# An adaLN block on one core: its opening stage is dealt out anew among VectorE, ScalarE, GpSimd and TensorE

**Profiler page.** The page is one execution under the profiler, slowest core; times in us unless marked ns, Lnnn a source line. Parts: engine busy times, 40 slices in busy tenths (PEclk is TensorE's granted clock), DMA queues, the critical chain, the costliest instruction groups (busy, mean ns, idle before and its releaser), DMA issues.

```text
span 90.3 us, 1405 instructions
## 1 busy us (share of the span) xinstructions
PE 82.7 (92%) x461; PEld 69.9 (77%) x461; DVE 72.4 (80%) x185; ACT 50.1 (55%) x97; POOL 21.2 (24%) x37
## 2 busy tenths in 40 slices
PE   3989719999999999999999999999999999999950
PEld 3749318898888887877778799988887788999950
DVE  4057699945999999999958397985999999998670
ACT  2200826659999997959904143288977667700000
POOL 3012794430456415300031200346300000000000
PEclk9999555899999999999999999999999999999999
DMA  1699999999600000000000000000000000003341
GB/s 40 134 356 395 380 389 386 404 411 363 200 9 0 0 0 4 0 0 0 7 0 0 0 0 0 0 0 0 0 7 0 0 4 0 0 0 116 123 174 59
DMA packets 5307, 8.95 MB, mean 99 GB/s; under 512 B 818, under 2 KB 2738, under 8 KB 5300
## 3 DMA queue, kind: packets, MB, share of 16 engines
q1 hardware_dynamic: 4720, 8.78, 27.1%
q10 hardware_dynamic: 580, 0.07, 0.5%
HBM read 7.81 MB, written 1.05 MB: 98 GB/s over the span
## 4 chain that ended last, share of the span: by engine, by line
PE 51%; DVE 29%; DMA 7%; issue 4%; ACT 2%; POOL 2%; SPq 1%; DVEq 0%
PE bank L944 23%; PE bank L911 8%; DMA x<-x_in 7%; PE bank L986 6%; PE bank L993 5%; PE bank L907 5%; DVE hm_lo L437 5%; DVE xn L426 3%; DVE stats L411 2%; PE bank L759 2%; PE bank L900 2%; DVE ks L512 2%; DVE hm_hi L433 2%; DVE kc L509 2%; POOL rstd L686 2%
## 5 line engine op out<-in xcount | busy, mean ns | idle before, releaser
L944 PE MATMUL bank<-hm_hi,w12q 128*128 128x512 f32 (+1 forms) x52 | 14.8, 365 | 0.0
L944 PE MATMUL bank<-hm_lo,w12q 128*128 128x512 f32 (+1 forms) x52 | 14.4, 358 | 0.0
L686 POOL TENSOR_TENSOR rstd<-var_eps,minus_half 128x2 f32<-128x2 f32 x8 | 5.6, 697 | 28.5 <-DVE neg_mean L418 28.5
L281 ACT ACTIVATE hm<-bank,mod,scale 128x256 f32<-128x256 f32 x16 | 8.2, 563 | 7.4 <-PE bank L759 4.3
L986 PE MATMUL bank<-w3q,hid_hi 128*128 128x256 f32 x48 | 10.7, 283 | 0.0
L944 PEld LDWEIGHTS bank<-hm_lo,w12q 128*128 128x128 f32 x52 | 9.2, 187 | 1.6
L944 PEld LDWEIGHTS bank<-hm_hi,w12q 128*128 128x128 f32 x52 | 9.0, 188 | 1.4
L386 ACT ACTIVATE sig<-bank 128x512 f32<-128x512 f32 (+1 forms) x12 | 7.1, 594 | 5.1 <-PE bank L944 5.0
L993 PE MATMUL bank<-w3q,hid_lo 128*128 128x256 f32 x40 | 9.9, 283 | 0.0
L986 PEld LDWEIGHTS bank<-w3q,hid_hi 128*128 128x128 f32 x48 | 8.7, 192 | 0.0
L379 ACT ACTIVATE hid_hi<-hid 128x512 fp32r<-128x512 f32 (+1 forms) x12 | 7.6, 633 | 2.0 <-DVE hid L642 1.9
(11 more groups left out here) (107 smaller groups left out, 173.8 us busy)
## 6 DMA issues: line engine op xcount, KB each, us to landing
w<-w_t SPq DMA_DIRECT2D x2, 704.0 KB, 10.6
wm<-wmod SPq DMA_DIRECT2D x1, 768.0 KB, 12.2
out<-x SPq DMA_DIRECT2D x3, 256.0 KB, 2.1
w<-w_t SPq DMA_DIRECT2D x1, 640.0 KB, 12.3
x<-x_in SPq DMA_DIRECT2D x2, 256.0 KB, 5.4
wm<-wmod SPq DMA_DIRECT2D x1, 512.0 KB, 5.6
w_in<-w_in_t SPq DMA_DIRECT2D x1, 512.0 KB, 7.3
x<-x_in SPq DMA_DIRECT2D x1, 512.0 KB, 8.2
```

Of the source, the lines that this page charges most:

```text
L281: nc.scalar.activation(hm[:, k, pair_cols(i)], turn_bank[layer][i][:, k * 2 * P:(k + 1) * 2 * P], ACT.Identity, bias=mod[:, shift_c, k:k + ...
L686: nc.gpsimd.tensor_tensor(rstd[:, layer, pair], var_eps[:, layer, pair], minus_half[:, :], ALU.pow).then_inc(rstd_ready, 1)
L944: last = nc.tensor.matmul(up_bank[n % 3][m][:, cs], w12q[:, k, c0[m]:c0[m] + P], t[:, k, h * N + cs.start:h * N + cs.stop], start=(i == 0 ...
```

**Timings so far.**

| what | value |
|---|---|
| median of 3 runs | 92.34 us (91.95 to 92.41) |
| profiled execution | 92.23 us, of which the span is 90.3 us |
| TensorE busy | 82.7 us, 92% of the span |
| VectorE busy | 72.4 us, 80% |
| ScalarE busy | 50.1 us, 55% |
| GpSimd busy | 21.2 us, 24% |
| granted clock, 9.0 to 13.9 us | 0.55 of full |
| granted clock, 13.9 to 16.0 us | 0.50 of full |
| chain that ended last | PE 51%, DVE 29%, DMA 7% |

**Computes.**

```python
mod = (silu(c) @ wmod).reshape(1, 6, 1, 256)      # c: 1 x 256
sa, ca, ga, sb, cb, gb = ...                      # the six parts; ga, gb get a least size of 0.25
h = layernorm(x) * (1 + ca) + sa                  # x: 1024 x 256
Q, K, V = split(h @ W_in.T + b_in)                # 3 x 256 columns
Q, K = rope(Q, 128), rope(K, 128)
A = sum over tokens of (K / norm(K)) * V          # 256 numbers
x = x + ga * ((A * Q) @ W_out.T + b_out + h)
h = layernorm(x) * (1 + cb) + sb
quantize(w) = clip(round(w / mean(abs(w))), -1, 1)
x = x + gb * ((sigmoid(h @ quantize(w1).T) * (h @ quantize(w2).T)) @ quantize(w3).T)
```

**Patch.** The high part of the key and value weights moves from ScalarE to VectorE, the low parts (key, value, query, bias row) from GpSimd to VectorE. Normalisation of token pairs 2 and 3 moves from ScalarE to VectorE. The modulation weights `CA` and `SA` are loaded apart, and key weights come ahead of the second pair of tokens. A dummy product stands before each of the first four modulation columns. `abs_sums(0)`, `gamma(0)` and `threshold(0)` move to later places. The waits ahead of the product for `SB` are not touched.

```diff
-KEEP_WARM = 4
+KEEP_WARM = 5
 # sync: loads
-            sp.dma_start(wm[:, :, 0:GA * D], wmv[:, :, 0:GA * D]).then_inc(wm_a_loaded, 16)
+            for v in (CA, SA):
+                sp.dma_start(wm[:, :, v * D:(v + 1) * D], wmv[:, :, v * D:(v + 1) * D]).then_inc(wm_a_loaded[v], 16)
+            sp.dma_start(w_in[:, :, 0:2 * D], wv[:, :, 0:2 * D]).then_inc(w_kv_loaded, 16)
             sp.dma_start(x[:, 2:4, :], xv[:, 2:4, :]).then_inc(x_loaded[1], 16)
-            sp.dma_start(w_in[:, :, 0:2 * D], wv[:, :, 0:2 * D]).then_inc(w_kv_loaded, 16)
 # scalar
-            act.wait_ge(w_kv_loaded, 16)
-            nc.scalar.activation(w_hi[:, :, 0:2 * D], w_in[:, :, 0:2 * D], ACT.Identity).then_inc(w_hi_ready, 1)
-            abs_sums(0)
-            norm_apply(0, 2)
-            norm_apply(0, 3)
-            modulate(0, 2)
             for t in range(TILES):
...
                 if t == 1:
+                    modulate(0, 2)
+                if t == 2:
                     modulate(0, 3)
+                    abs_sums(0)
...
-                if t == 2:
+                if t == 4:
                     signs(0)
 # vector
             norm_apply(0, 0)
-            dve.wait_ge(x_loaded[1], 16)
-            norm_stats(0, 1)
-            dve.wait_ge(mod_summed, 1)
+
+            def w_hi_part(cs):
+                nc.vector.tensor_copy(w_hi[:, :, cs], w_in[:, :, cs]).then_inc(w_hi_ready, 1)
+
+            def w_lo_part(k, cs, n):
+                dve.wait_ge(w_hi_ready, n)
+                nc.vector.tensor_tensor(w_lo[:, k, cs], w_in[:, k, cs], w_hi[:, k, cs].bitcast(F32), ALU.subtract
+                                        ).then_inc(w_lo_ready, 1)
+
+            dve.wait_ge(w_kv_loaded, 16)
+            w_hi_part(slice(0, 2 * D))
+            dve.wait_ge(mod_summed, 2)
             nc.vector.tensor_scalar(scale1[:, :], misc_cols(CA, GA), 1.0, None, ALU.add).then_inc(mod_a_ready, 1)
             nc.vector.tensor_copy(mod[:, SA, :], misc_cols(SA, CA)).then_inc(mod_a_ready, 1)
+            w_lo_part(0, slice(0, 2 * D), 1)
+            dve.wait_ge(x_loaded[1], 16)
+            norm_sums(0, 1)
+            high_hm(0, 0)
+            norm_moments(0, 1)
+            low_hm(0, 0)
             norm_apply(0, 1)
-            split_hm(0, 0)
+            w_lo_part(1, slice(0, 2 * D), 1)
+            dve.wait_ge(brow_hi_ready, 1)
+            nc.vector.tensor_tensor(brow_r[32:33, :], brow[32:33, :], brow_r[32:33, :].bitcast(F32), ALU.subtract
+                                    ).then_inc(brow_lo_ready, 1)
             dve.wait_ge(x_loaded[2], 16)
             norm_stats(0, 2)
             split_hm(0, 1)
+            norm_apply(0, 2)
             norm_stats(0, 3)
-            threshold(0)
-            dve.wait_ge(mod_summed, 2)
+            dve.wait_ge(mod_summed, 3)
...
+            rope_k(0)
+            norm_apply(0, 3)
             split_hm(0, 2)
+            dve.wait_ge(w_q_loaded, 16)
+            w_hi_part(slice(2 * D, 3 * D))
+            split_hm(0, 3)
+            for k in range(KC):
+                w_lo_part(k, slice(2 * D, 3 * D), 2)
+            times_v(0)
+            sum_kv(0)
+            rope_k(1)
+            times_v(1)
+            sum_kv(1)
             dve.wait_ge(ident_loaded, 16)
             for k in range(KC):
                 nc.vector.tensor_scalar(gate_at[:, k, :], ...)
-            rope_k(0)
-            dve.wait_ge(w_q_loaded, 16)
-            nc.vector.tensor_copy(w_hi[:, :, 2 * D:], w_in[:, :, 2 * D:]).then_inc(w_hi_ready, 1)
-            split_hm(0, 3)
-            times_v(0)
-            sum_kv(0)
+            threshold(0)
             quantise(0, 0, 1)
-            rope_k(1)
-            times_v(1)
-            sum_kv(1)
             rope_k(2)
 # tensor
             def mod_columns(v0, v1, busy=None):
                 for m in range(v0 * KC, v1 * KC):
+                    if busy is not None:
+                        keep_warm(busy, 1)
...
-            mod_columns(SA, GA)
+            for v in (CA, SA):
+                pe.wait_ge(wm_a_loaded[v], 16)
+                mod_columns(v, v + 1, busy=bank[6])
             turn(0, 0, first=True)
             keep_warm(bank[6], KEEP_WARM)
-            turn(0, 1)
-            kv_tiles(0, 1)
+            kv_tiles(0, 1, turn_next=1)
             pe.wait_ge(wm_ga_loaded, 16)
             pe.wait_ge(mod_a_ready, 2)
             mod_columns(GA, SB)
-            gamma(0)
+            kv_tiles(2)
             turn(0, 2)
-            kv_tiles(2)
+            kv_tiles(3)
             turn(0, 3)
             pe.wait_ge(rows_src_ready, 1)
             spread(bank[6][:, D:2 * D], 1).then_inc(rows_spread, 1)
-            kv_tiles(3)
             kv_tiles(4)
+            pe.wait_ge(mod_ga_ready, 1)
+            gamma(0)
             pe.wait_ge(hm_ready, KC * PAIRS)
             spread(bank[3][:, 0:D], 2).then_inc(rows_spread, 1)
             kv_tiles(5)
```

More of the change, by code:

```diff
@@ L165, in adaln_block @@
             sem("c_loaded"), sem("ident_loaded"), sem("bcol_loaded"), sem("brow_loaded"))
-        wm_a_loaded, wm_ga_loaded, wm_b_loaded = sem("wm_a_loaded"), sem("wm_ga_loaded"), sem("wm_b_loaded")
+        wm_a_loaded = {SA: sem("wm_sa_loaded"), CA: sem("wm_ca_loaded")}
+        wm_ga_loaded, wm_b_loaded = sem("wm_ga_loaded"), sem("wm_b_loaded")
         w_kv_loaded, w_q_loaded, w_out_loaded = sem("w_kv_loaded"), sem("w_q_loaded"), sem("w_out_loaded")
@@ L262, in _ @@
             act.dma_start(c[:, :], c_cols).then_inc(c_loaded, 16)
+            act.wait_ge(brow_zeroed, 1)
+            for r in (0, 32):
+                act.dma_start(brow[r:r + 1, :], b_in[:, 0:2 * D]).then_inc(brow_loaded, 16)
             act.dma_start(ident[:, :], ident_in).then_inc(ident_loaded, 16)
@@ L266, in _ @@
             nc.scalar.activation(sig_c[:, :], c[:, :], ACT.Sigmoid).then_inc(sig_c_ready, 1)
-            act.wait_ge(brow_zeroed, 1)
-            for r in (0, 32):
-                act.dma_start(brow[r:r + 1, :], b_in[:, 0:2 * D]).then_inc(brow_loaded, 16)
+            act.wait_ge(brow_loaded, 32)
+            nc.scalar.activation(brow_r[:, :], brow[:, :], ACT.Identity).then_inc(brow_hi_ready, 1)
             act.dma_start(bq[:, :], b_q_cols).then_inc(bcol_loaded, 16)
@@ L283, in modulate, with norm_apply @@
                                          ).then_inc(hm_ready, 1)
[L286 to L290, removed]
+            def norm_apply(i):
+                act.wait_ge(norm_ready, PAIRS + i + 1)
+                act.wait_ge(xn_ready, TILES + 2 * i)
                 for t in (2 * i, 2 * i + 1):
-                    nc.scalar.activation(xn[:, t, :], src[:, t, :], ACT.Identity, bias=neg_mean_rstd[:, layer, t:t + 1],
-                                         scale=rstd[:, layer, t:t + 1]).then_inc(xn_ready, 1)
-            act.wait_ge(w_kv_loaded, 16)
-            nc.scalar.activation(w_hi[:, :, 0:2 * D], w_in[:, :, 0:2 * D], ACT.Identity).then_inc(w_hi_ready, 1)
+                    nc.scalar.activation(xn[:, t, :], x1[:, t, :], ACT.Identity, bias=neg_mean_rstd[:, 1, t:t + 1],
+                                         scale=rstd[:, 1, t:t + 1]).then_inc(xn_ready, 1)
             act.wait_ge(mod_a_ready, 2)
             modulate(0, 0)
-            act.wait_ge(brow_loaded, 32)
-            nc.scalar.activation(brow_r[:, :], brow[:, :], ACT.Identity).then_inc(brow_hi_ready, 1)
             modulate(0, 1)
@@ L338, in _ @@
                     nc.scalar.activation(g2_r[:, :], bank[6][0:33, D:2 * D], ACT.Identity).then_inc(g2_hi_ready, 1)
-                if t == 2:
+                if t == 4:
                     signs(0)
-                if t == 4:
                     spread_rows(2, bank[3][:, 0:D], 2)
@@ L367, in _ @@
             signs(2)
-            norm_apply(1, 0)
+            norm_apply(0)
             act.wait_ge(mod_b_ready, 3)
@@ L387, in _ @@
                 if n == 0:
-                    norm_apply(1, 2)
+                    norm_apply(2)
                 if n == 3:
@@ L404, in _, with norm_sums, norm_moments @@
                 nc.vector.memset(two_rows[r:r + 1, :].bitcast(F32), 1.0).then_inc(selector_set, 1)
-            def norm_stats(layer, i):
+            def norm_sums(layer, i):
                 src = (x, x1)[layer]
-                n = layer * TILES + 2 * i
                 for t in (2 * i, 2 * i + 1):
                     nc.vector.bn_stats(stats[:, layer, t, :], src[:, t, :]).then_inc(stats_ready, 1)
+            def norm_moments(layer, i):
+                n = layer * TILES + 2 * i
                 for m, t in enumerate((2 * i, 2 * i + 1)):
@@ L419, in norm_stats @@
                                         -1.0, None, ALU.mult).then_inc(var_ready, 1)
+            def norm_stats(layer, i):
+                norm_sums(layer, i)
+                norm_moments(layer, i)
             def norm_apply(layer, i):
@@ L427, in norm_apply, with high_hm, low_hm @@
                                             rstd[:, layer, t:t + 1], ALU.subtract, ALU.mult).then_inc(xn_ready, 1)
-            def split_hm(layer, i):
```

(32 more changed lines are left out.)

**Effect.** The kernel now needs 8.2% more time.

With the change the kernel took 101.09 us (median of 4 runs, 99.98 to 103.29) against 92.38 us before (4 runs, 91.95 to 92.92): 1.0821 times as long, 95% interval 1.0725 to 1.0917. The profiled execution took 102.17 us with a span of 100.4 us. It is one of the two longer of the four executions; the other two took 99.98 and 100.01 us, with spans of 98.1 us, and the ratio is taken from these.

The account below looks back on a forecast made before the run. VectorE's list was taken to bound the kernel up to 40.80 us, TensorE from there. A start about 2.6 us late, up to 1.5 us of clock and up to 1 us gain, not summed explicitly, gave 95.0 us, range 92.9 to 96.9.

Parts of the forecast that it names:

- Slower, because of the threshold: Threshold behind two rotations and sums on VectorE: ready at 29 to 29.8 us, product for SB about 2.6 us late; slower 0.85.
- The clock, "up to 1.5 us more": TensorE behind its stop: an idle stretch of 2 to 3 us may halve the clock for the next tiles, up to 1.5 us.
- around a like gap: Kernel before, earlier on TensorE: clock said to be at 0.50 around a gap like the 2 to 3 us idle stretch forecast.
- GpSimd's burden on VectorE comes off: VectorE: two normalisations (2.89 against 0.73 us) and two low parts (about 1 us each) no longer stretched; some 4 us back.
- "A gain of up to 1 us" from the rest: VectorE up to 40.80 us: some 4 us back, about 5.2 us new work, 3.5 us idle to hold the difference.
- VectorE's list alone set the pace: Up to 40.80 us, where TensorE starts the output product, VectorE's list was taken to set the pace.
- sparse feeding of TensorE from 20 to 28 us: Rival in the early-threshold experiment: sparse feeding halves the clock whatever the threshold does; time above 97 us; no chance given.
- VectorE's added work is the cost: Rival in the early-threshold experiment: TensorE waits as long elsewhere, time above 96 us with a full clock; no chance given.

**Why the prediction was right in its cause and wrong in its size.**

**The main cause.** The first threshold, a small VectorE instruction, was moved behind two rotations and sums, while TensorE still waits for it ahead of the modulation product for SB. In the profiled execution TensorE stopped for 2.94 us, that product started 3.8 us late (30.99 us against 27.18 us), and the clock of TensorE fell to half from 31.3 to 45.0 us. Moving the threshold alone back to an earlier place in the changed kernel brought it to 92.16 us, level with 92.27 us before. Filling the stop with 13 dummy products kept the full clock and gave 95.27 us. Moving the threshold late in the kernel before, with the quantisation and the mean magnitude's product that go with it, made that 100.16 us; the whole change took 101.09 us.

**Slower, because of the threshold: right.** The forecast counted 20.2 us of VectorE work between the landing of the key weights and the threshold, put the threshold near 29.8 us with 0.8 us of idle time, and let TensorE start 2.6 us late. In the profiled execution the threshold came at 30.69 us and the start was 3.8 us late. VectorE took up the key weights at 8.30 us, 0.4 us sooner than counted, and worked for 20.5 us, so the count was good. The idle time was 1.9 us: 0.91 us for the modulation products of CA and SA, 0.59 us for the inverse deviation of pair 1, and 0.41 us for the modulated pair 3. Part of the miss belongs to that execution: in the trace with the stop filled, with the same work ahead of it, the threshold came at 30.1 us and the product for SB at 30.4 us, 3.2 us late. There the late start alone cost 3.0 us (95.27 against 92.27 us).

**The clock, "up to 1.5 us more": the step that failed.** The forecast named the fall of the clock, but sized it for the next tiles only, 1.5 us at most, which at half speed is a stretch of about 3 us. In the profiled execution it lasted through two key tiles, three groups of modulation products and the first query part, from 31.3 to 45.0 us. With the stop filled the kernel took 95.27 us, with the stop idle 100.0 us in the executions that the ratio is taken from: the clock cost 4.7 us. In the profiled execution, which took 102.17 us, the stretch from the product for SB to the output product grew by 6.3 us. This term is why 101.09 us lies above the forecast range of 92.9 to 96.9 us. That the run with the full clock, 95.27 us, is so near the forecast of 95.0 us is partly luck: the forecast doesn't say how much of the clock's cost and of the gain from the rest of the change is in the 95.0 us, and its late start was too small.

The forecast took the clock of the kernel before, at half "around a like gap", for its model. The trace of before shows that it fell there ahead of the gap. Its stretches, and TensorE at the end of the gap:

```profile
6.00:9.00 3.00, 2.47 (x21) 2.13 (x20) 1.93 (x10) 0.00 (x0) 0.89 (x2) 1.00 1.02 378
9.00:10.00 1.00, 1.00 (x6) 0.86 (x5) 0.46 (x5) 0.56 (x1) 0.55 (x1) 0.73 1.06 390
10.00:11.00 1.00, 0.79 (x2) 0.07 (x1) 0.82 (x2) 1.00 (x3) 0.76 (x3) 0.50 1.06 370
...
16.00:17.00 1.00, 1.00 (x5) 0.78 (x5) 0.97 (x4) 0.66 (x2) 0.63 (x1) 0.86 1.03 398
```

```profile
13.12 1.11 PE L759 MATMUL bank<-ident,xn 128*128 128x128 f32 x4 [2.33 <-DVE xn L426]
```

The clock (the third number from the end) fell at about 9.5 us, while TensorE was busy and had just run sixteen single-column modulation products and four transposes; the gap of 2.33 us came 1.3 us later, and the clock was back at about 16.3 us. So this was not a case of a gap and what it costs. Its length was still the better warning: 6.8 us at half clock stand for up to 3.4 us, not 1.5 us, and even that is below 4.7 us. What decides the length stays open.

The Trainium skill, on the page "TensorE: Matmul & The Clock Gate", Part 1, says that the clock has two levels, 1.2 and 2.4 GHz, as long as only one or two cores are busy, and that it is set by how busy TensorE has been of late. The trace agrees on the two levels: the clock stands at 0.50 or 1.00 of full, with values between only in stretches that hold a change, and the six products of a key tile take 2.77 us at the one and 1.50 us at the other.

**GpSimd's burden on VectorE comes off: right.** Two normalisations that took 2.89 us beside GpSimd's low part took 0.74 us after, and two low parts of the activations that took 1.64 and 1.67 us took 0.69 us each. The Trainium skill, on the page "SBUF — State Buffer", section "SBUF: two separate sides", says that VectorE and GpSimd share a pair of ports: of a GpSimd instruction and a VectorE instruction that needs the pair, the one that starts first holds it to its end, and the other stands still. These times agree in the direction; no run here isolates the ports.

**"A gain of up to 1 us" from the rest: none.** With the threshold early the rest of the change was worth 92.16 against 92.27 us, ratio 0.9982 with 1 inside its interval. The front end is faster at first: in the changed kernel key tiles 0 and 1 are done and the next modulation product starts at 16.7 us instead of 18.3 us. That is given back by 27 us: TensorE then waits 1.1 us for the normalisation of pair 3, which now stands behind a rotation on VectorE, and 0.7 us for ScalarE's sums of the weights' magnitudes, which now stand behind its copies of key tiles. With the threshold early the product for SB starts at 27.39 us against 27.18 us before. The forecast let VectorE's list alone set the pace up to the output product; but TensorE was busy all the time from 16 to 40 us in the kernel before, so a freer VectorE could gain little there. The half clock from 9 to 16 us cost the kernel before little or nothing: the one of its 13 executions with a mean granted clock of 1.000 took 92.85 us, their median is 92.27 us.

**The rivals.** That sparse feeding of TensorE from 20 to 28 us brings the clock down is refuted: with the threshold early this stretch was as sparse (2.90 us busy of 4 from 20 to 24 us, as in the changed kernel) and the clock stayed full, and in the kernel before with the late threshold TensorE was busy for all of it and the clock fell. That VectorE's added work is the cost is refuted by the same run with the threshold early. What stays open is what decides when the clock comes back: one dummy ahead of each modulation column behind the stop gave 99.81 us and a return near 41.6 us, but the kernel before with the late threshold returned at about 40 us without them.

**What to carry to other kernels.**

When an instruction moves later in one engine's list, look up every wait on its semaphore, on other engines above all: here a 0.15 us instruction with an old wait decided some 8 us. Price a stop of TensorE as the late start and the clock that it loses, and give the second a wide range: take the whole stretch until the clock returns, not the gap, from a place in the same trace where it fell. Here that stretch, 6.8 us, would have priced it at up to 3.4 us; it cost 4.7 us. Where the stop can't be moved, products into a bank that is free at that time keep the clock up: 13 of them were worth 4.7 us here (100.0 to 95.27 us).

**What the hardware showed that was not expected.**

A stop of about 3 us left TensorE at half clock for longer than the stop, with TensorE busy all that time: 13.7 us in the profiled execution of the change (31.3 to 45.0 us), 10.2 us in that with dummies among the modulation columns (31.4 to 41.6 us), 6.8 us in that of the kernel before with the late threshold (33.4 to 40.2 us). The fall itself showed only once TensorE worked again: the granted clock was 1.00 from 28 to 31 us, with TensorE idle, and fell 0.3 us behind the stop in the change and 1.5 us behind it in the kernel before with the late threshold.

The kernels whose clock fell behind the stop also vary more in time. The four executions of the changed kernel span 3.3 us (99.98 to 103.29), with mean granted clocks from 0.895 to 0.944, and those of the kernel before with the late threshold 3.6 us; those with the stop filled or the threshold early span 0.4 and 0.5 us. Which stretch makes the difference isn't shown, since only one execution of each kernel has a trace.
